# Routing the last batch of a four-batch language tower in two groups, moving the wait for the expert stores, and combining the first batch tile by tile

**Profile.** One profiled execution on the slowest core, in us unless ns is written; L12 is line 12 of the kernel. 1 busy time (PEld: TensorE's weight loads), 2 busy tenths in 40 slices (PEclk: granted clock), 3 DMA queues, 4 the chain that ended last, 5 costly groups with the idle time before them and its releaser, 6 DMA issues.

```text
span 1656.6 us, 27068 instructions
## 1 busy us (share of the span) xinstructions
PE 1517.1 (92%) x9146; PEld 956.9 (58%) x9146; DVE 945.2 (57%) x2599; ACT 842.7 (51%) x2040; POOL 444.3 (27%) x316
## 2 busy tenths in 40 slices
PE   6899999864999992999998988999999999999988
PEld 5566667653666661465665555565656565655654
DVE  5488878962111112556557687575756566667541
ACT  3687877631222221466665655556465646464632
POOL 5203030632000004400001443333424334343200
PEclk9999999986999996999999999999999999999999
DMA  4896000424111121340000100000000000000000
GB/s 105 284 348 227 1 1 14 151 81 187 49 45 47 46 83 59 99 140 14 14 1 14 52 4 4 4 4 4 4 4 9 10 4 17 4 30 4 29 14 19
DMA packets 73593, 92.40 MB, mean 56 GB/s; under 512 B 6350, under 2 KB 64788, under 8 KB 73460
## 3 DMA queue, kind: packets, MB, share of 16 engines
q1 hardware_dynamic: 67748, 75.07, 13.6%
q0 software_dynamic: 5712, 15.61, 3.1%
HBM read 39.68 MB, written 48.89 MB: 53 GB/s over the span
## 4 chain that ended last, share of the span: by engine, by line
PE 43%; DVE 10%; issue 4%; ACT 3%; POOL 1%; DMA 0%; ACTq 0%; DVEq 0%; POOLq 0%
PE pair L2007 9%; PE pair L1975 6%; PE pair L1891 5%; PE pair L1922 5%; PE pair L1902 4%; PE pair L1990 3%; PE pair L1942 3%; PE pair L2015 3%; DVE local_prob L1511 2%; DVE xn L1569 2%; ACT local_prob L1685 2%; PE pair L1984 1%; PE pair L1948 1%; DVE sb_w L1528 1%; DVE local_prob L1490 1%
## 5 line engine op out<-in xcount | busy, mean ns | idle before, releaser
L641 DVE TENSOR_TENSOR_SCAN sb_prod<-big,scan_floor 128x128 f32<-128x128 f32 (+3 forms) x256 | 208.5, 879 | 32.3 <-ACT big L717 16.0
L1694 ACT ACTIVATE local_probT<-pair 128x512 f32<-128x512 f32 x192 | 111.4, 593 | 208.8 <-PE pair L1902 207.8
L1685 ACT ACTIVATE local_prob<-local_prob,local_neg_max 128x256 f32<-128x256 f32 (+3 forms) x384 | 190.3, 500 | 22.5 <-DVE local_neg_max L1490 22.1
L1398 POOL TENSOR_TENSOR local_rnorm<-local_norm_sq,half 128x16 f32<-128x16 f32 x32 | 93.2, 2912 | 382.1 <-DVE local_norm_sq L1542 382.1
L2007 PE MATMUL pair<-local_probT,big 128*128 128x512 f32 (+1 forms) x352 | 159.6, 603 | 3.2 <-ACT local_probT L1772 3.2
L1074 PE MATMUL pair<-big,moe_x_inT 128*128 x312 | 149.2, 602 | 0.6 <-ACT moe_x_inT L1039 0.6
L1902 PEld LDWEIGHTS pair<-ident,local_prob 128*128 128x128 f32 x768 | 86.4, 142 | 70.1 <-issue 54.1
L1902 PE MATMUL pair<-ident,local_prob 128*128 128x128 f32 x768 | 118.5, 281 | 4.4 <-DVE local_prob L1506 2.5
L1511 DVE TENSOR_TENSOR local_prob<-local_prob,local_inv 128x512 f32<-128x512 f32 (+1 forms) x128 | 119.0, 930 | 4.4
L1019 DVE TENSOR_TENSOR moe_hidden<-pair,moe_act_gate 128x512 f32<-128x512 f32 x39 | 27.0, 692 | 162.0 <-PE pair L1074 162.0
L717 ACT ACTIVATE big<-pair 128x128 f32<-128x128 f32 (+3 forms) x256 | 98.4, 446 | 33.0 <-PE pair L801 31.5
(11 more groups left out here) (235 smaller groups left out, 2802.8 us busy)
## 6 DMA issues: line engine op xcount, KB each, us to landing
moe_in<-sb_zero SPq DMA_DIRECT2D x1, 17280.0 KB, 53.0
moe_out<-sb_zero SPq DMA_DIRECT2D x1, 17280.0 KB, 103.3
big<-w SPq DMA_DIRECT2D x8, 1024.0 KB, 12.0
moe_x_in<-moe_in SPq DMA_DIRECT2D x39, 128.0 KB, 2.0
moe_out<-moe_y_out POOLq DMA_DIRECT2D x39, 128.0 KB, 2.0
big<-w SPq DMA_DIRECT2D x8, 512.0 KB, 7.5
big<-wqkv SPq DMA_DIRECT2D x2, 1536.0 KB, 6.8
big<-w SPq DMA_DIRECT2D x4, 640.0 KB
```

The lines of the kernel that those rows point to most:

```text
L641: dve.tensor_tensor_scan(prod[s % 2][:, qd, 0:w][:, ::-1], keep[s % 2][:, qd, 0:w][:, ::-1], scan_floor[:, N - w:N][:, ::-1], 0.0, ALU.mul ...
L1685: last = act.activation(own, own, ACT.Exp, bias=neg_max[:, a % 2, hd:hd + 1], scale=-1.0, accum_out=sums[:, a % 2, hd:hd + 1])
L1694: act.activation(probT[:, k, :], RING[SLOT["t", no] % 3], ACT.Copy).then_inc(turned_sb, 1)
```

**Old kernel.**

| what | value |
|---|---|
| time, median of 3 runs | 1655.83 us (1654.2 to 1658.17) |
| the profiled execution: time, span | 1658.19 us, 1656.6 us |
| mean granted TensorE clock | 0.964 of full speed |
| busy in the span: TensorE, VectorE, ScalarE, GpSimd | 92%, 57%, 51%, 27% |
| 355 to 364 us: TensorE busy, granted clock, DMA share | 6.10 us, 0.69, 0.00 |
| 364 to 379 us: the same | 6.73 us, 0.61, 0.89 |
| 379 to 386 us: the same | 0.18 us, 0.50, 1.03 |
| 386 to 395 us: the same | 0.00 us, 0.50, 0.39 |
| 404 to 410 us: the same | 6.00 us, 0.93, 0.12 |
| 632 to 638 us: the same | 0.00 us, 0.63, 0.06 |
| 638 to 657 us: the same | 0.00 us, 0.50, 0.28 |
| 665 to 673 us: the same | 8.00 us, 1.00, 0.21 |
| TensorE's waits of 655 to 760 us | 27.5 us once on xn (VectorE L147), 2.9 us in all else |

**Reference program.**

```python
h = embedding(x)                                        # (4, 512, 256)
h = h + stick_breaking_attention(layernorm(h))          # 16 heads of 16

# mixture of experts: 8 experts, 2 per token, hidden size 512
x_flat = layernorm(h).reshape(2048, 256)
topk_logits, topk_idx = top_k(x_flat @ router, 2)
topk_weights = softmax(topk_logits)
# rows sorted by expert, each expert's rows through its own w13 and w2
gate, up = split(ragged_dot(x_sort, w13, group_sizes))
out_dispatch = ragged_dot(silu(gate) * up, w2, group_sizes)
h = h + sum over the two experts of out_dispatch * topk_weights

h = h + causal_attention(rms_norm(layernorm(h)))        # 8 heads of 64, gated
h = h + two_local_attention_layers(layernorm(h))        # window 128, with FFN
```

**Patch.**

- The last batch is routed in two groups (GROUPS): its first three tiles (group ROUTED) as soon as they have been added, inside the last attention steps, and its fourth tile (ROUTED + 1) afterwards. The two groups have PSUM banks of their own for logits and counts.
- GpSimd's order changes: the reciprocal root of the first three tiles, four scatters of batch 2, the weighing of the last tile, the other four, the root of the last tile, the scatters of the three tiles (6), those of the last (2).
- The seven late W13 loads wait for less than all, each for the last user of the memory it overwrites: one behind the last logits, two behind the last scans, four behind the last sum.
- The landing of the expert stores is no longer awaited by GpSimd at the end of the experts' block but ahead of the first gather in the next block. The output ring of the stores moves into `xn`, which outlives the block.
- The first batch has a semaphore for each tile's two gathers, and VectorE combines and takes the statistics tile by tile.

```diff
+        W13_AFTER_LOGITS, W13_AFTER_SCANS, W13_AFTER_SUMS = [1], [6, 7], [2, 3, 4, 5]
+        GROUPS = [range(b * T, (b + 1) * T) for b in range(B - 1)] + [range(NT - T, NT - 1), range(NT - 1, NT)]
+        ROUTED = len(GROUPS) - 2
         TURN_AT = [(0, 1), (5, 6), (9, 12)]
         LOGITS_AT, COUNT_AT = [2, 8, 13], [4, 10, 16]
-        CHOOSE_AT, PLACE_AT, SCATTER_AT = [2, 8, 13], [4, 10, 16], [6, 11, 19]
+        CHOOSE_AT, PLACE_AT, SCATTER_AT = [2, 8, 13], [4, 10, 16], [6, 11]
+
+        def by_expert(flat, n):
+            return flat[:, 0:MOE_E * n].rearrange("p (e t) -> p e t", e=MOE_E)
+
+        def route_bank(gr):
+            return ps_x if gr < ROUTED else ps_l[2 + gr - ROUTED]
+
+        def tiles_before(gr):
+            return GROUPS[gr][0]
...
                 sp.dma_start(W13[:, 0], w13[0].rearrange("(c p) n -> p c n", p=P)).then_inc(loaded_w, 16)
-                sp.wait_ge(out_ps, NT)
-                for e in range(1, MOE_E):
+                for e in W13_AFTER_LOGITS + W13_AFTER_SCANS + W13_AFTER_SUMS:
+                    if e == W13_AFTER_LOGITS[0]:
+                        sp.wait_ge(logits, 2 * STEPS)
+                    if e == W13_AFTER_SCANS[0]:
+                        sp.wait_ge(prods, 4 * STEPS)
+                    if e == W13_AFTER_SUMS[0]:
+                        sp.wait_ge(pv, STEPS)
+                        sp.wait_ge(oT_done, NT)
                     sp.dma_start(W13[:, e], w13[e].rearrange("(c p) n -> p c n", p=P)).then_inc(loaded_w, 16)
...
-                def scatter(b):
+                def scatter(gr, tiles):
                     pool.wait_ge(cleared, 32)
-                    pool.wait_ge(xn_done, (b + 1) * T)
-                    pool.wait_ge(route, b * R_ALL + R_SLOT)
-                    for t in range(b * T, (b + 1) * T):
+                    pool.wait_ge(xn_done, GROUPS[gr][-1] + 1)
+                    pool.wait_ge(route, gr * R_ALL + R_SLOT)
+                    for t in tiles:
...
+                def normalize(gr):
+                    mine = slice(GROUPS[gr][0] % T, GROUPS[gr][-1] % T + 1)
+                    pool.wait_ge(moments_done, 2 * (GROUPS[gr][-1] + 1) + gr + 1)
+                    pool.tensor_tensor(rstd[:, mine], var_eps[:, mine], half[:, mine], ALU.pow).then_inc(rstd_done, 1)
+                    if gr < ROUTED:
+                        pool.wait_ge(rstd_done, gr + 1)
+                        for n in GROUPS[gr]:
+                            t = n % T
+                            pool.tensor_scalar(xn_all[:, n, :], h[:, n, :], moments[:, t, 0:1],
                                                rstd[:, t:t + 1], ALU.subtract, ALU.mult).then_inc(xn_done, 1)
...
...
                     done = s - 2
                     if done >= 0 and done % QUADS == QUADS - 1 and done < STEPS:
                         weigh_v(done // S, done % S // QUADS)
-                    if s >= S and p == OUT_AT - QUADS:
+                    if S <= s < STEPS and p == OUT_AT - QUADS:
                         normalize(b - 1)
+                    if s == STEPS:
+                        normalize(ROUTED)
+                        scatter(ROUTED - 1, GROUPS[ROUTED - 1][0:2])
                     for rb, at in enumerate(SCATTER_AT):
                         if s == (B - 1) * S + at:
-                            scatter(rb)
-                scatter(B - 1)
+                            scatter(rb, GROUPS[rb])
+                scatter(ROUTED - 1, GROUPS[ROUTED - 1][2:T])
+                normalize(ROUTED + 1)
+                scatter(ROUTED, GROUPS[ROUTED])
+                scatter(ROUTED + 1, GROUPS[ROUTED + 1])
...
+                def measure(gr):
+                    first, n = tiles_before(gr), len(GROUPS[gr])
+                    base, mine = 2 * first + gr, slice(first % T, first % T + n)
+                    if gr >= 1:
+                        dve.wait_ge(xn_done, first)
+                    dve.wait_ge(h_done, first + n)
+                    for t in range(n):
+                        dve.bn_stats(stats[:, first % T + t, :], h[:, first + t, :]).then_inc(moments_done, 1)
+                    dve.wait_ge(moments_done, base + n)
+                    for t in range(n):
+                        dve.bn_aggr(moments[:, first % T + t, :], stats[:, first % T + t, :]).then_inc(moments_done, 1)
+                    dve.wait_ge(moments_done, base + 2 * n)
+                    dve.tensor_scalar(var_eps[:, mine], moments[:, mine, 1], EPS_LN, None, ALU.add).then_inc(moments_done, 1)
+
+                def normalize(gr):
+                    dve.wait_ge(rstd_done, gr + 1)
+                    for n in GROUPS[gr]:
+                        t = n % T
+                        dve.tensor_scalar(xn_all[:, n, :], h[:, n, :], moments[:, t, 0:1], rstd[:, t:t + 1],
+                                          ALU.subtract, ALU.mult).then_inc(xn_done, 1)
...
-                    if s >= S and p == OUT_AT - QUADS:
+                    if s == out_step(B - 1, T - 2):
+                        measure(ROUTED)
+                        normalize(ROUTED)
+                    if s == STEPS + 1:
+                        choose(ROUTED)
+                        place(ROUTED)
+                    if S <= s < STEPS and p == OUT_AT - QUADS:
                         measure(b - 1)
                     for rb in range(B - 1):
                         if s == (B - 1) * S + CHOOSE_AT[rb]:
                             choose(rb)
                         if s == (B - 1) * S + PLACE_AT[rb]:
                             place(rb)
-                last = B - 1
-                dve.wait_ge(rstd_done, B)
-                for t in range(T):
-                    dve.tensor_scalar(xn_all[:, last * T + t, :], batch(last, t), moments[:, t, 0:1],
-                                      rstd[:, t:t + 1], ALU.subtract, ALU.mult).then_inc(xn_done, 1)
+                last = ROUTED + 1
+                measure(last)
+                normalize(last)
                 choose(last)
                 place(last)
                 tables()
...
-                def count(b):
-                    pe.wait_ge(consts, 7)
-                    pe.wait_ge(route, b * R_ALL + R_EITHER)
-                    chose = either[:, :, :].rearrange("p e t -> p (e t)")
-                    pe.matmul(ps_x[:, 0:MOE_E * T], below[:], chose, start=True, stop=True)
-                    pe.matmul(ps_x[:, MOE_E * T:2 * MOE_E * T], ones[:], chose, start=True, stop=True).then_inc(counted, 1)
+                def count(gr):
+                    wide = MOE_E * len(GROUPS[gr])
+                    pe.wait_ge(consts, 11)
+                    pe.wait_ge(route, gr * R_ALL + R_EITHER)
+                    ps, chose = route_bank(gr), either_all[:, 0:wide]
+                    pe.matmul(ps[:, 64:64 + wide], below[:], chose, start=True, stop=True)
+                    pe.matmul(ps[:, 64 + wide:64 + 2 * wide], ones[:], chose, start=True, stop=True).then_inc(counted, 1)
...
-                pe.wait_ge(kept, 2 * STEPS)
+                    if s == STEPS:
+                        pe.wait_ge(kept, 2 * STEPS)
+                        for n in range(C):
+                            turn_r(ROUTED, n, ps_l[n])
+                    if s == STEPS + 1:
+                        router_logits(ROUTED)
+                        count(ROUTED)
+                last = ROUTED + 1
+                pe.wait_ge(piece_done, B * NP + C * last)
                 for n in range(C):
                     turn_r(last, n, ps_l[n])
-                pe.wait_ge(h_done, NT)
                 router_logits(last)
                 count(last)
...
-        y_out = st("y_out", [P, K, D])
...
                     pool.wait_ge(y_done, j + 1)
                     place = pool.value_load(tile_at[0:1, j:j + 1], min_val=0, max_val=MOE_TILES - 1)
                     pool.dma_start(ys_tiles[:, bass.ds(place, 1), :], y_out[:, j % K, :].unsqueeze(1)).then_inc(stored[j % K], 16)
-                for k in range(K):
-                    pool.wait_ge(stored[k], 16 * len(range(k, MOE_ROW, K)))
...
+        gathered = [[sem(f"gathered0_{t}") for t in range(T)]] + [[sem(f"gathered{b}")] for b in range(1, B)]
...
+                                                                          axis=0)).then_inc(gathered[b][t if b == 0 else 0], 16)
+
+                for k in range(MOE_RING):
+                    pool.wait_ge(ys_stored[k], 16 * len(range(k, MOE_ROW, MOE_RING)))
                 for b in range(B):
                     for t in range(T):
...
+
+                def combine_first():
+
+                    for t in range(T):
+                        dve.wait_ge(gathered[0][t], 16 * 2)
+                        for k in range(2):
+                            if k == 1:
+                                dve.wait_ge(combined, 2 * t + 1)
+                            dve.scalar_tensor_tensor(h[:, t, :], y_in[:, k, t, :], share[:, k, t:t + 1], h[:, t, :],
+                                                     ALU.mult, ALU.add).then_inc(combined, 1)
```

(92 more changed lines are left out.)

88 lines of the change are left out of this document (39 added, 49 removed).

**Effect.** Run time went down by 0.82%.

The changed kernel takes 1644.20 us (median of 5 runs, 1641.48 to 1646.15), the one before 1657.64 us in the same series (1654.20 to 1660.45). The ratio is 0.9918, 95% interval 0.9899 to 0.9936: 13.4 us faster, 10.6 to 16.7 us by the interval.

What follows compares the result with a forecast made beforehand. The prediction took the serial chain in the two seams around the experts, where TensorE stands still, as the bound: 1655.8 - 8.5 - 4.2 = 1643.1 us. It predicted 1643.2 us, range 1639.5 to 1649.

Steps and rivals of the forecast that it cites:

- Total: Whole kernel: 1655.8 us less 8.5 and 4.2 us for the stretches ahead of and behind the experts; predicted 1643.2 us.
- First seam: Ahead of the experts: routing three tiles early ends the last work near 383.5 us instead of 391.85; gain 8 to 9 us.
- The weights land earlier: Ahead of the experts: weights, four of them issued near 363 us, land earlier than before; no gain of its own given.
- Second seam: Behind the experts: landing overlaps the engines' meeting, some 2 us, and tile-wise combining shortens the tail; gain 4 to 4.5 us.
- the limit named for the second: Tile-wise combining behind the experts: GpSimd can take the root only after its twelfth gather, limiting this part to about 2.5 us.
- Little should be given back: Behind both seams TensorE is again busy without gaps, so time taken off there should come off the end; no size given.
- The strongest way to the other side: Inserted routing delays the fourth tile's projection 15 us, not 5; scatters end past 393 us, kernel 1659 us; slower: chance 0.04.

Runs made afterwards that it cites:

- The second seam's part alone: Kernel before, with only the stores' landing awaited ahead of the first gather and the first batch combined tile by tile: 1654.26 us against 1658.66, ratio 0.9985.
- the first seam's part alone: Kernel before, with only routing in two groups, GpSimd's new order and early weight loads; behind the experts as before: 1644.57 us against 1658.66, ratio 0.9917.

**Why the prediction was right, and where a step of it missed.**

The main cause: three tiles of the last batch are routed while its fourth is still in the attention, so that only one tile's routing and eight scatters stand behind it. That took the first seam, from the addition of the third tile to the first expert matmul, from 47.6 us to 36.2 us. With this part of the change alone, its early weight loads included, the kernel took 1644.57 us against 1658.66, ratio 0.9917, and the first seam was 36.6 us. The early loads are a condition of it: without them the same routing leaves a seam of 42.5 us.

- **Total: right, and closer than its terms.** The two seams were to give 12.7 us (1643.2 us); 13.4 us were measured (10.6 to 16.7), and 1644.2 us lies in the range given. But in the traces the two seams and the experts between them lost 16.4 us, 3.7 more than forecast, and the forecast counted from 1655.8 us where the kernel before took 1657.6 beside the changed one. That forecast and median lie within 1 us is partly luck.
- **First seam: right mechanism, gain sized too small.** 8 to 9 us were forecast; the traces show 11.4. The terms that missed, counted from the third tile's addition:
  - The early routing was to hold up the projection of the fourth tile by about 5 us, by what it puts ahead of it on TensorE and VectorE; it did by 3.7, and 2.6 of them came from GpSimd, which the forecast left out there. GpSimd issues four scatters of batch 2 ahead of its product `sb_oT`, which the projection reads: the input was ready at 357.38 us, the product began at 360.01 (before, 359.54 and 359.62), and ended at 361.28. With the weight loads late the routing's two counts were over at 356.8 us, and still the projection waited for that product and began 2.6 us later than before. The counts, which ran from 361.70 to 362.60 us, added the last 1.1 us.
  - The router logits of three tiles were put at 2.7 us from the rate of before (3.55 us for sixteen matmuls, 222 ns each, at granted clock 0.50, which is 1.2 GHz), but took 1.51 us for twelve, 126 ns each. They now run right behind the last attention work, where the granted clock was 1.00, which is 2.4 GHz. The Trainium skill, "TensorE: Matmul & The Clock Gate", section "What's actually happening", describes a clock that is 1.2 GHz by default and that activity releases to 2.4 GHz; the granted clock in these two places agrees with that.
  - From the fourth tile's addition to the end of the last work 13.5 us were forecast; it was 12.2 (366.32 to 378.50 us). GpSimd's six scatters of the three tiles fit into that time, as said.
  - From there to the first expert matmul 6.2 us were carried over; it was 5.9.
- **"The weights land earlier" was told as a side remark and is a condition.** With the loads late again in the changed kernel the first seam was 42.5 us, 6.3 us longer, and the kernel took 1648.28 us against 1658.66 (ratio 0.9947): the first expert matmul waits for all the weights, and the last of them landed at 387.7 us, 0.4 us ahead of it. With the change it landed at 378.0 us, 6.4 us ahead. With the loads early in the kernel before the seam stayed at 47.7 us, and the time was 1660.13 us against 1658.08, within the scatter. Before, the last landed at 387.8 us, out of sight behind scatters that lasted until 391.85 us.
- **It is not GpSimd's idle time.** With batch 2's scatters issued earlier in the kernel before, the seam grew to 53.3 us and the kernel took 1659.20 us against 1658.66: the last batch's scatters still waited for their slots, and the fourth tile's projection came 5.4 us later behind the scatters now ahead of it.
- **Second seam: right.** 4 to 4.5 us were forecast; from the last store's issue to the next stage's first turn it fell from 25.9 to 21.9 us. With this part alone it was 21.8 us. With the change but the first batch combined as a whole it was 24.3 us, so the landing gives 1.6 us (2 forecast) and the tile-wise combining 2.4 (2.5 forecast); the limit named for the second is met, as the moments were ready at 635.86 us and the root began at 636.94, right behind GpSimd's twelfth gather (ended 636.91). The Trainium skill, "DMA: Bandwidth & Descriptors", section "Anatomy of one DMA — SWDGE (gpsimd) path", puts a fixed cost of about 2 us on a DMA from GpSimd, most of it the receipt of the write; the 128 KB stores here land 2.0 us after their issue, so the 1.6 us taken off are most of one such landing.
- **"Little should be given back": not settled.** The two seams and the experts between them lose 16.4 us in the traces, and the spans of these same two executions differ by 16.7; the medians differ by 13.4, with an interval that holds 16.4. TensorE's waits in the 100 us behind the second seam are the same but for the one of the seam itself. But the rest behind the second seam was 999.0 to 1001.0 us in the four traces with the second seam shortened and 997.5 to 999.1 in the four without, means of 999.8 and 998.2. The second seam's part alone gave 2.5 us by the ratio (0.9985, 0.9969 to 1.0001) and 4.4 us by the medians (1654.26 against 1658.66), and the whole change took no less time than the first seam's part alone (ratios 0.9918 and 0.9917). So up to 1.6 us of the second seam's 4.0 may be lost later; no run tells that from scatter.
- **The strongest way to the other side did not come:** it needed the fourth tile's projection 15 us late, and it was 3.7.

**What to carry to other kernels.**

Where a stage can't begin before a whole batch has been sorted into places, sort all but the last tile early, and keep what must follow it as short as possible: one tile's chain took 12.2 us here where four tiles' took 27.0. Then look at what else ended inside the old wait: loads that were hidden behind 27 us were not hidden behind 12. Move both together, and judge a seam by its own length between two fixed events, since the whole time of the kernel before scattered from 1652.99 to 1661.48 us in one series.

**What the runs showed of the hardware that was not expected.**

- **TensorE's clock gives a little extra.** The wait ahead of the experts fell from 18.8 to 11.5 us, and TensorE was at half clock for a shorter time after it: windows of 2 us show granted clock 0.78 at 404 to 406 us before (first expert matmul 398.01) and 0.71 at 388 to 390 us after (384.42). Worked out from these (0.78 is 0.88 us of 2 at half clock, 0.71 is 1.16 us), that makes about 6.9 and 4.7 us at 1.2 GHz, and the experts' stretch went from 233.6 to 232.6 us. The length of the wait doesn't decide this alone: with the scatters reordered in the kernel before the wait was 18.8 us again, yet the granted clock was 0.78 at 406.8 to 408.8 us behind a first expert matmul at 402.81, about 4.9 us at 1.2 GHz, and the stretch was 232.6 us. In these three traces the stretch is shorter where the time at half clock is; what sets that time stays open. The windows, with TensorE's busy time first and the granted clock ahead of the last two columns, of the kernel before:

```profile
402.00:404.00 2.00, 2.00 (x5) 0.95 (x4) 0.00 (x0) 0.87 (x2) 0.00 (x0) 0.50 0.00 0
404.00:406.00 2.00, 2.00 (x5) 0.90 (x4) 0.00 (x0) 0.00 (x0) 0.00 (x0) 0.78 0.24 66
```

and of the changed kernel:

```profile
386.00:388.00 2.00, 2.00 (x3) 0.82 (x3) 0.00 (x0) 0.00 (x0) 0.00 (x0) 0.50 0.40 95
388.00:390.00 2.00, 2.00 (x6) 0.80 (x5) 0.00 (x0) 0.61 (x2) 0.00 (x0) 0.71 0.17 55
```

- **A small VectorE operation waited for GpSimd.** The two comparisons `moe_chosen` of 128x24 took 2.06 us in the changed kernel and ended at 361.33 us, together with GpSimd's product `sb_oT` (360.01 to 361.28 us). With the weights late the same two were over before that product began and took 0.28 us:

```profile
355.56 0.28 DVE L592 TENSOR_TENSOR moe_chosen<-moe_numbers,moe_best_f 128x24 f32<-128x24 f32 x2
...
357.40 1.28 POOL L538 TENSOR_TENSOR sb_oT<-sb_summed,big 128x512 f32<-128x512 f32 x1
```

  In the changed kernel with the first batch combined as a whole, the comparisons took 0.28 us again, and the next operation ran beside the product instead and took 1.86 us, where it takes 0.18 in the changed kernel:

```profile
362.27 0.28 DVE L598 TENSOR_TENSOR moe_chosen<-moe_numbers,moe_best_f 128x24 f32<-128x24 f32 x2
362.59 1.86 DVE L602 TENSOR_TENSOR moe_either<-moe_chosen 128x24 f32<-128x24 f32 x1
363.12 1.27 POOL L544 TENSOR_TENSOR sb_oT<-sb_summed,big 128x512 f32<-128x512 f32 x1
```

  Of the 1.8 us at most 1.1 delay the fourth tile's projection, which began at 362.43 us and needs the product, ended at 361.28, in any case. The Trainium skill, "SBUF — State Buffer", section "Who interferes with whom", says that a VectorE instruction with both inputs in SBUF contends with a GpSimd instruction that reads SBUF, through a shared port pair that it calls an exclusive lock; the trace agrees in that the comparisons ended only 0.05 us behind the product, though they are shown to begin 0.74 us ahead of it.
- **The next stage's first DMAs are slow under the weight traffic.** With the loads late, the next block's first loads were issued 6.7 us behind the tables instead of 3.8, and the first of them took 5.9 us to land instead of 2.0, while DMA share stood at 1.02 to 1.03 from 366 to 386 us. For the start of the experts this mattered by 0.4 us at most: they need all the weights, which landed at 387.7 us, and the first matmul began at 388.09. Which part of the block's beginning was slowed was not tried.
